# First loads split over two issuing engines, and the start of a small vision tower reordered

## The edit

It touches the start, up to the first attention products, and swaps two products after it.

- ScalarE issues nine of the first loads, SyncE seven, interleaved; the second tile's patches come in two halves, the base rows of the last three tiles in two loads, and SyncE goes on to the later loads only when the four attention weight loads have landed.
- Nine products on zeros instead of seven stand before the first embedding.
- The third tile's norm is finished without the fourth's interleaved in it, and VectorE instead of GpSimd makes its low part. The third embedding has a bank of its own.
- The bias added to the base rows of tiles 2 to 4 is made by ScalarE (`bias_rows`) and added by GpSimd, not VectorE.
- The attention weights are split in four pieces instead of two; `qk(0)` waits for each piece by itself, and for the part of the third tile that it reads.
- The first transpose stands inside the fourth embedding, the second and third inside the fifth; `kv(3)` stands ahead of `outer(1)`.

The diff, without the new semaphores and the removed forms of moved helpers:

```diff
-XW_COLUMNS = [(0, 0, D), (D, D + MAIN, TAIL), (D + TAIL, D, MAIN), (2 * D, 2 * D, D + EXPERTS)]
-XW_SPLITS = [(0, 2 * D), (2 * D, D + EXPERTS)]
+XW_COLUMNS = [(D + TAIL, D, MAIN), (D, D + MAIN, TAIL), (0, 0, D), (2 * D, 2 * D, D + EXPERTS)]
+XW_SPLITS = [(D + TAIL, MAIN), (MAIN, 2 * TAIL), (0, MAIN), (2 * D, D + EXPERTS)]
...
+THIRD_COLS = COLS["base"][0] + 4 * D
...
+PIECES = (2, 2, 1, 1, 1)
...
-WARMING = 7
+WARMING = 9
...
+        def load_small(queue, a, b, sem_):
+            queue.dma_start(small_sb[:, a:b], small[:, a:b]).then_inc(sem_, 16)
+
+        def load_patches(queue, t, i=0):
+            a, n = TILES[t]
+            w = PATCH_K * n // PIECES[t]
+            a = PATCH_K * a + w * i
+            queue.dma_start(patch_sb[:, a:a + w], patches[:, a:a + w]).then_inc(s_patch[t][i], 16)
+
+        def load_patch_w(queue, i):
+            w = PATCH_K * D // PIECES[0]
+            queue.dma_start(patch_sb[:, PATCH_K * T + w * i:PATCH_K * T + w * (i + 1)],
+                            patch_w_in[:, w * i:w * (i + 1)]).then_inc(s_patch_w[i], 16)
+
+        def load_xw(queue, i):
+            to, at, n = XW_COLUMNS[i]
+            queue.dma_start(xw_raw[:, :, to:to + n], x_w[:, :, at:at + n]).then_inc(s_xw[i], 16)
+
...
-            load_patch_w(0)
-            load_first_patches(0)
-            load_patch_w(1)
-            load_first_patches(1)
-            load_small(0, BASE_COLS, s_first)
-            load_patches(1)
-            load_patches(2)
-            load_small(BASE_COLS, FIRST_COLS, s_second)
-            load_patches(3)
-            for to, at, n in XW_COLUMNS:
-                sp.dma_start(xw_raw[:, :, to:to + n], x_w[:, :, at:at + n]).then_inc(s_xw, 16)
-            load_patches(4)
-            load_small(FIRST_COLS, SMALL_COLS, s_small)
+            load_patch_w(sp, 0)
+            load_patch_w(sp, 1)
+            load_patches(sp, 1, 0)
+            load_patches(sp, 2)
+            load_patches(sp, 3)
+            load_xw(sp, 2)
+            load_xw(sp, 3)
+            for i in range(len(XW_COLUMNS)):
+                sp.wait_ge(s_xw[i], 16)
+            load_small(sp, FIRST_COLS, SMALL_COLS, s_small)
...
+        embed_bank = [0, 1, 4, 0, 1]
...
+            def embed(t, ks=range(PATCH_K)):
...
+                per = PATCH_K // PIECES[t]
+                if t >= 3 and ks[0] == 0:
+                    pe.wait_ge(s_h, t - 2)
                 tile = patch_sb[:, PATCH_K * a:PATCH_K * (a + n)].rearrange("p (k t) -> p k t", k=PATCH_K)
...
+                for k in ks:
+                    if k % per == 0:
+                        if t == 0:
+                            pe.wait_ge(s_patch_w[k // per], 16)
+                        pe.wait_ge(s_patch[t][k // per], 16)
+                    last = pe.matmul(ps[0:n, embed_bank[t], 0:D], tile[:, k, :], patch_w[:, k, :],
                                      start=(k == 0), stop=(k == PATCH_K - 1))
-                last.then_inc(s_embed, 1)
+                if ks[-1] == PATCH_K - 1:
+                    last.then_inc(s_embed, 1)
...
                 a, n = TILES[t % NT]
                 if t == 0:
-                    pe.wait_ge(s_second, 16)
+                    pe.wait_ge(s_third, 16)
                 pe.wait_ge(s_tok_hi, t + 1)
-                pe.wait_ge(s_tok_lo, t + 1)
+                if t == 2:
+                    pe.wait_ge(s_tok_lo_2, 1)
+                else:
+                    pe.wait_ge(s_tok_lo, t if t > 2 else t + 1)
...
-                pe.wait_ge(s_xT, 3 if j == 0 else NT)
+                pe.wait_ge(s_xT, 2 if j == 0 else NT)
                 if j == 0:
+                    pe.wait_ge(s_xT_half, 1)
+                    pe.wait_ge(s_h, 3)
                     pe.wait_ge(s_xw_hi, 1)
-                    pe.wait_ge(s_xw_lo, 1)
-                    pe.wait_ge(s_xw_lo_1, 1)
+                    pe.wait_ge(s_k_lo, 1)
                     pe.wait_ge(s_zero, 1)
                 else:
                     pe.wait_ge(s_qk_summed, 3)
                     pe.wait_ge(s_q_copied, 2)
                 im = slice(HALF_I * j, HALF_I * (j + 1))
                 for i, c in enumerate((D + TAIL, MAIN, 0)):
+                    if j == 0 and i >= 1:
+                        pe.wait_ge(s_xw_hi, i + 1)
+                        pe.wait_ge(s_xw_lo, i)
                     product(ps[:, 4 + i, 0:HALF_I * EVEN], *x_weights(c, c + 128),
...
-                    pe.wait_ge(s_xw_hi, 2)
+                    pe.wait_ge(s_xw_hi, 4)
                     pe.wait_ge(s_xw_lo, 3)
                     pe.wait_ge(s_h, NT)
...
-            embed(3)
+            embed(3, range(0, 3))
             turn(0)
-            embed(4)
+            embed(3, range(3, PATCH_K))
+            embed(4, range(0, 2))
             turn(1)
+            embed(4, range(2, 5))
             turn(2)
+            embed(4, range(5, PATCH_K))
...
+            kv(3)
             outer(1)
-            kv(3)
...
-                    for i in range(3):
-                        last = act.activation(x1T[:, i, first:end, 0:TOK],
-                                              turned[:, i, k:k + w].rearrange("p (m t) -> p m t", t=TOK), ACT.Copy)
+                    def images(first, end, k, w):
+                        return act.activation(x1T[:, :, first:end, 0:TOK],
+                                              turned[:, :, k:k + w].rearrange("p i (m t) -> p i m t", t=TOK), ACT.Copy)
+
+                    if first < HALF_I < end:
+                        early = (HALF_I - first) * TOK
+                        images(first, HALF_I, k, early).then_inc(s_xT_half, 1)
+                        last = images(HALF_I, end, k + early, w - early)
+                    else:
+                        last = images(first, end, k, w)
                     if k + w < n:
...
+            def high_xw(i):
+                c, n = XW_SPLITS[i]
+                for to, at, w in XW_COLUMNS:
+                    if to < c + n and c < to + w:
+                        act.wait_ge(s_xw[XW_COLUMNS.index((to, at, w))], 16)
+                act.activation(xw_hi[:, :, c:c + n], xw_raw[:, :, c:c + n], ACT.Copy).then_inc(s_xw_hi, 1)
+
+            load_patches(act, 0, 0)
+            load_patches(act, 0, 1)
+            load_small(act, 0, BASE_COLS, s_first)
+            load_patches(act, 1, 1)
+            load_small(act, BASE_COLS, THIRD_COLS, s_second)
+            load_small(act, THIRD_COLS, FIRST_COLS, s_third)
+            load_xw(act, 0)
+            load_xw(act, 1)
+            load_patches(act, 4)
             act.wait_ge(s_idle, 1)
             act.activation(sig_g[:, 0, 0:1], idle[:, 0:1], ACT.Sigmoid)
+            act.wait_ge(s_first, 16)
+            for t in range(2, NT):
+                act.activation(bias_rows[:, t - 2, :], col("b"), ACT.Copy,
+                               scale=col("token_is_patch")[:, t:t + 1]).then_inc(s_bias_rows, 1)
             high_of(0)
-            act.wait_ge(s_xw, 16 * len(XW_COLUMNS))
-            for c, n in XW_SPLITS:
-                act.activation(xw_hi[:, :, c:c + n], xw_raw[:, :, c:c + n], ACT.Copy).then_inc(s_xw_hi, 1)
+            high_xw(0)
+            high_xw(1)
+            high_xw(2)
             high_of(1)
             take_xT(0)
             high_of(2)
             take_xT(1)
             take_xT(2)
+            high_xw(3)
             high_of(3)
             high_of(4)
             copy_q(0)
...
-            def low_xw(c, n, i):
-                low(xw_lo[:, i, c:c + n], xw_raw[:, i, c:c + n], xw_hi[:, i, c:c + n], s_xw_lo)
+            def low_xw(i):
+                c, n = XW_SPLITS[i]
+                pool.wait_ge(s_xw_hi, i + 1)
+                low(xw_lo[:, :, c:c + n], xw_raw[:, :, c:c + n], xw_hi[:, :, c:c + n], s_xw_lo)
+
+            def base_of(t):
+
+                n = TILES[t][1]
+                pool.wait_ge(s_second if t < 4 else s_third, 16)
+                pool.wait_ge(s_bias_rows, t - 1)
+                pool.tensor_tensor(base[0:n, t, :], base[0:n, t, :], bias_rows[0:n, t - 2, :], ALU.add).then_inc(s_base_pool, 1)
 
             pool.wait_ge(s_zero, 1)
             root_of(0)
+            base_of(2)
             root_of(1)
+            base_of(3)
             low_tok(0)
             root_of(2)
-            pool.wait_ge(s_xw_hi, 1)
-            low_xw(*XW_SPLITS[0], 0)
+            base_of(4)
             low_tok(1)
+            low_xw(1)
+            low_xw(2)
             root_of(3)
-            low_tok(2)
+            low_xw(3)
             root_of(4)
-            pool.wait_ge(s_xw_hi, 2)
-            low_xw(*XW_SPLITS[1], 0)
             low_tok(3)
-            low_xw(*XW_SPLITS[1], 1)
             low_tok(4)
             scale_q(0)
 
...
                 if old is not None:
                     dve.wait_ge(s_dve, c_at)
                     y_at = mark(dve.tensor_tensor(root[0:k, old, 4:5], root[0:k, old, 3:4], g, ALU.mult))
-                    if old >= 3:
-                        dve.wait_ge(s_tok_lo, old - 2)
+                    if old == 5:
```

(58 more changed lines are left out.)

## What the kernel has to compute

```python
# x: [16, 3, 96, 96]; 36 patches of 768 values and one class token: 37 rows of 192 an image, 592 in all
h = concat(cls, patches @ W + b + pos)                      # embedding
q, k, v = split(layernorm(h) @ w_qkv.T)                     # 12 heads of 16
q, k = q / sum_tokens|q|, k / sum_tokens|k|                 # L1 norm over an image's 37 tokens
h = h + (q @ (k.T @ v)) @ w_proj.T + b_proj                 # per image and head
h = h + moe(layernorm(h))                                   # 16 experts of 96, top 4 in 2 of 4 groups,
                                                            # and a shared expert of 192
```

## Where the time went without the edit

| | before |
|---|---|
| Median time | 118.86 us |
| The profiled execution's own time, its span in the trace | 118.82 us, 117.0 us |
| TensorE matmul busy, share of the span | 108.6 us, 93% |
| TensorE's share of the chain that ended last | 82% |
| VectorE, ScalarE, GpSimd busy | 51.8, 46.6, 60.2 us |
| Stretch 4.0 to 8.5 us: matmul busy, loads | 2.84 of 4.50 us, 325 GB/s |
| Stretch 8.5 to 17.2 us: matmul busy, loads | 8.70 of 8.70 us, 390 GB/s |
| Stretch 17.2 to 19.4 us: matmul busy, loads | 0.53 of 2.20 us, 315 GB/s |
| Granted TensorE clock | 1.00 in every stretch |

### Its profile

How to read it: one execution, slowest core, us unless ns; L and a number is a source line. 1 busy time by engine, 2 the same in 40 slices (tenths; PEclk the granted TensorE clock), 3 DMA queues, 4 the chain that set the end, 5 groups by cost and what they waited for, 6 DMA issues and landing times.

```text
span 117.0 us, 2195 instructions
## 1 busy us (share of the span) xinstructions
PE 108.6 (93%) x758; PEld 100.2 (86%) x758; DVE 51.8 (44%) x178; ACT 46.6 (40%) x114; POOL 60.2 (51%) x99
## 2 busy tenths in 40 slices
PE   6959985998999999999999999999999999999990
PEld 2449974987899798897889999999999999999980
DVE  0046999617701395879627199213111111111431
ACT  5000555563564404357596777324313131111100
POOL 8201686509599626445414603399995949423000
PEclk9999999999999999999999999999999999999999
DMA  3999999400006660000003300468994000000005
GB/s 102 295 364 369 395 407 343 206 10 3 0 3 182 185 179 0 0 6 0 0 0 59 120 6 16 150 228 236 262 257 117 0 0 0 6 0 0 0 0 155
DMA packets 6940, 13.63 MB, mean 117 GB/s; under 512 B 1377, under 2 KB 3330, under 8 KB 6802
## 3 DMA queue, kind: packets, MB, share of 16 engines
q1 hardware_dynamic: 6930, 13.50, 36.6%
HBM read 13.01 MB, written 0.49 MB: 115 GB/s over the span
## 4 chain that ended last, share of the span: by engine, by line
PE 82%; DVE 5%; DMA 5%; issue 2%; SPq 2%; ACT 2%; DVEq 0%; ACTq 0%
PE ps L382 41%; PE ps L589 19%; PE ps L407 7%; PE ps L487 5%; DMA patch_sb<-in_patches 5%; PE ps L469 4%; PE ps L423 2%; PE ps L504 2%; DVE h_tok L1049 1%; DVE stats L998 1%; SPq L301 1%; SPq L306 1%; PE ps L389 1%; ACT x1T L689 0%; DVE h_tok L1238 0%
## 5 line engine op out<-in xcount | busy, mean ns | idle before, releaser
L382 PE MATMUL ps<-x1T,moe_hi 128*128 128x256 f32 (+3 forms) x168 | 40.6, 310 | 0.3 <-DVE hid L1132 0.2
L382 PE MATMUL ps<-x1T,moe_lo 128*128 128x256 f32 (+3 forms) x112 | 32.5, 298 | 0.0
L382 PEld LDWEIGHTS ps<-x1T,moe_hi 128*128 128x128 f32 (+1 forms) x168 | 28.2, 185 | 1.2 <-issue 0.4
L847 POOL TENSOR_TENSOR moe_lo<-moe_raw,moe_hi 128x512 fp32r<-128x512 f32 (+1 forms) x14 | 17.4, 1253 | 15.0 <-ACT moe_hi L703 15.0
L589 PE MATMUL ps<-patch_sb,hid 128*128 128x192 f32 (+3 forms) x140 | 24.7, 326 | 0.0
L747 ACT ACTIVATE wide<-ps,small_sb 128x336 f32<-128x336 f32 (+2 forms) x23 | 11.9, 516 | 27.7 <-PE ps L382 27.6
L1132 DVE SCALAR_TENSOR_TENSOR wide<-ps,small_sb,wide 128x256 f32<-128x256 f32 (+1 forms) x18 | 9.4, 521 | 29.7 <-PE ps L382 29.1
L589 PEld LDWEIGHTS ps<-patch_sb,hid 128*128 128x128 f32 (+3 forms) x140 | 22.1, 182 | 0.2
L382 PEld LDWEIGHTS ps<-x1T,moe_lo 128*128 128x128 f32 (+1 forms) x112 | 20.7, 185 | 0.1
L860 POOL TENSOR_TENSOR root<-root,half_power 128x1 f32<-128x1 f32 (+1 forms) x10 | 5.5, 553 | 14.3 <-DVE root L1010 14.3
L407 PEld LDWEIGHTS ps<-patch_sb 128*128 128x128 f32 (+1 forms) x60 | 9.7, 186 | 3.2 <-DMA patch_sb<-in_patch_w 2.4
(11 more groups left out here) (103 smaller groups left out, 153.3 us busy)
## 6 DMA issues: line engine op xcount, KB each, us to landing
moe_raw<-in_moe_w SPq DMA_DIRECT2D x7, 512.0 KB, 3.5
patch_sb<-in_down_w SPq DMA_DIRECT2D x1, 1344.0 KB, 6.2
patch_sb<-in_patches SPq DMA_DIRECT2D x3, 384.0 KB, 5.9
patch_sb<-in_patch_w SPq DMA_DIRECT2D x2, 288.0 KB, 3.7
patch_sb<-c_dram SPq DMA_DIRECT2D x2, 222.0 KB, 3.4
xw_hi<-c_dram SPq DMA_DIRECT2D x2, 222.0 KB, 4.6
c_own<-c_dram SPq DMA_DIRECT2D x2, 222.0 KB, 5.1
small_sb<-in_small SPq DMA_DIRECT2D x1, 422.5 KB, 6.0
```

Of the source, the lines that this page charges most:

```text
L382: last = pe.matmul(o, a, b, start=(i == 0), stop=(i == len(terms) - 1))
L847: pool.tensor_tensor(o, x, hi.bitcast(f32), ALU.subtract).then_inc(done, 1)
```

## Measured

New time over old: 1.0114, so slower.

| | before | after |
|---|---|---|
| Median time | 118.98 us | 120.47 us (120.14 to 120.48) |
| Ratio after/before, 95% interval | | 1.0114 [1.0075, 1.0153] |
| Span of the profiled execution | 117.0 us | 118.3 us |
| TensorE matmul busy | 108.6 us, 93% | 109.5 us, 93% |
| TensorE's share of the chain that ended last | 82% | 67% |

The median of before is 118.98 us here, over the times taken beside those of after as well.

What follows compares the result with a forecast made beforehand. The prediction took TensorE to bound the start. 2.3 us saved up to the first attention product and 0.4 us from the exchanged state product, less about 0.5 us of waits, made -2.2 us: 116.6 us, range 115.6 to 118.0.

Steps and rivals of the forecast that it cites:

- The embeddings begin at about 5.0 us: Start of TensorE's work: two more warm-up products cost 2 x 0.45 us, so the embeddings begin at about 5.0 us.
- The loads, issued from two engines, then stay ahead: Embeddings on TensorE: without waits for patches, the third embedding ends at about 11.3 us instead of 12.6, 1.3 us gained.
- The third norm alone: Third tile, sum to end of normed rows: 4.06 us shrinks by 1.2 us, with VectorE making the low part.
- The first attention product at 17.1 us: First attention product on TensorE: begins at about 17.1 us, 2.3 us earlier than 19.39 us.
- The floor of 16.7 us: TensorE's start: 60 records and three transposes from 5.0 us cannot end before about 16.7 us.
- About 0.5 us should come back as waits: Fourth tile's norm, later relative to TensorE, and value products needing the last weight piece: about 0.5 us lost again.
- The exchanged state product: Swapped state product on TensorE, where 0.44 us was idle before: 0.4 us more gained.
- The way to the other side: Attention weights land late, ScalarE stands before their high parts, the chain to the first attention product grows 3.5 us: 120.1 us.

## Afterwards

### Why the prediction was wrong

It forecast 116.6 us, a gain of 2.2 us, and the kernel takes 120.47 us against 118.98. **The main cause is that VectorE was held up by GpSimd on the very chain that was to be shortened:** a product of one column in the third tile's norm lasts 2.59 us instead of 0.2 to 0.3, exactly until an unbroken run of five GpSimd operations ends (16.92 and 16.91 us). With GpSimd's order altered, so that it is idle at that moment, the product took 0.22 us and the kernel 119.27 us, 1.2 us of the 1.5 us lost. With a wait that cut the run short the product took 1.22 us (119.58 us); with one operation of 0.72 us added to the run it took 3.27 us (121.51 us, part of it probably a clock that fell afterwards). So the hold accounts for most of the loss against before. That the forecast gain stays out even without it has a second cause, waits that come back behind the first attention product: with GpSimd's order altered and the loads put back as well, that product came 1.93 us earlier than before and the kernel still took 118.84 us.

Step by step:

- **"The embeddings begin at about 5.0 us."** They began at 4.79 us, and in three other profiles of kernels with loads from two engines at 5.09 to 5.54 us; in the two latest TensorE waited 0.38 and 0.79 us for patches there.
- **"The loads, issued from two engines, then stay ahead": 1.3 us at the third embedding.** It was 0.4 us (the third tile's sum at 12.28 instead of 12.68 us). The forecast's own terms, 5.0 us and 36 records of 0.17 us, give 11.1 and not the 11.3 us that it used; the larger miss is that the loads did not stay ahead. TensorE waited 0.88 us, until 9.05 us, for the second half of the second tile. By then the two queues had moved, in the DMA view of the kernel after from 0 to 9.05 us (queue, kind, packets, MB, share):

```profile
q1 hardware_dynamic: 734, 1.59, 49.8%
q10 hardware_dynamic: 694, 1.06, 32.5%
```

  The first is SyncE's. Its weights and patches through the fourth tile are 2 x 288 + 192 + 2 x 384 KB, 1.57 MB: by these bytes both later tiles had come in beside the half tile that TensorE was waiting for on ScalarE's queue. The order of need held within each queue and not between them. The Trainium skill, page "DMA: Bandwidth & Descriptors", section "Queues, rings and completion order", says that each DMA engine goes round-robin between the queues that have work; these two rows agree, in that both queues moved beside each other. With the loads put back on SyncE alone, in the earlier order, the wait was 0.39 us, the sum came at 12.04 us and the kernel took 120.02 us. That this part costs about 0.4 us is likely, the medians differ so as the change stands (120.47 to 120.02) and with GpSimd's order altered too (119.27 to 118.84), but each pair's intervals overlap.
- **The third norm alone, 1.2 us less from the sum to the normed rows.** This is the step that failed and turned the sign. The forecast counted the fourth tile's steps between as a loss and put a wait for GpSimd at nothing. In the kernel before those steps fill time in which VectorE could hardly have gone on: GpSimd works at a subtraction from 14.50 to 15.61 us, and the product, which comes at 15.33 us, ends at 15.63. The chain from the sum to the end of the normed rows grew from 4.06 to 5.44 us (12.28 to 17.72). With only the third norm finished first, and all else as before, it went from 3.68 to 3.57 us up to the start of the normed rows, since two products were held for 0.95 and 0.47 us. GpSimd's run is made of base rows that the change moved there from VectorE, the second tile's low part and two of the four weight pieces.
- **The first attention product at 17.1 us.** It was 19.67 us. With GpSimd's order altered and the loads put back it was 17.46 us, close to the forecast. The floor of 16.7 us for TensorE's own work was not reached there, although the embeddings began at 4.55 us and not at 5.0.
- **"About 0.5 us should come back as waits", the rest of what is saved up to the first attention product reaching the end.** The fourth norm does start later, as forecast, but the size was far too small. From the first attention product to the first state product the kernel before takes 5.67 us (19.39 to 25.06), the kernel after 7.25 us (19.67 to 26.92): 1.58 us come back. With GpSimd's order altered and the loads put back it is 7.93 us (17.46 to 25.39): 2.26 us come back and eat the 1.93 us gained, and that kernel takes 118.84 us, as long as before. The traces name the waits (there 0.98 us for the fourth tile's split rows, then 0.35 and 0.37 us); how much of them is VectorE's order and how much GpSimd's queue wasn't tried and stays open.
- **The exchanged state product, 0.4 us.** From the first state product to the fifth value product before takes 6.38 us (25.06 to 31.44), after 5.85 us (26.92 to 32.77): 0.53 us, close to the forecast. The fifth value product of the kernel before:

```profile
31.44 0.44 PE L382 MATMUL ps<-xw_hi,x1T 128*128 128x384 f32 x1
```

- **The way to the other side: attention weights that land late, 120.1 us.** The measured time is near this one by accident. In the kernel after ScalarE makes the high parts of the first three weight pieces straight behind the first tile's high part, without a wait for a load:

```profile
12.30 1.01 ACT L789 ACTIVATE xw_hi<-xw_raw 128x256 fp32r<-128x256 f32 x3
```

The sum of the measured steps is +0.28 to the first attention product, +1.58 to the first state product, -0.53 behind it: +1.33 us, and the spans differ by 1.3 us.

### What to carry to other kernels

Before a step on VectorE is brought forward, look at what GpSimd does at the new moment: a tiny product that reads two operands from SBUF can wait for several GpSimd operations on end (2.59 us over five here), so work moved from VectorE to GpSimd may come back as a wait on the chain. An interleaved neighbour that looks like a delay may be filling such a wait. It also has a deadline of its own: follow the next tile to the point where TensorE wants it. Loads spread over two queues need their order checked across the queues, since a later load on one goes beside an earlier one on the other.

### What the runs showed of the hardware

VectorE's product was held over several GpSimd operations, until the run's end:

| kernel | product starts, lasts | product ends | GpSimd's run ends |
|---|---|---|---|
| after | 14.33, 2.59 us | 16.92 | 16.91 |
| wait that breaks the run | 15.12, 1.22 us | 16.34 | 16.33 |
| one more operation | 14.67, 3.27 us | 17.94 | 17.92 |
| loads put back | 14.09, 2.59 us | 16.68 | 16.66 |
| GpSimd idle at that time | 14.81, 0.22 us | 15.03 | (idle 14.78 to 15.14) |

The Trainium skill, page "SBUF — State Buffer", section "Who interferes with whom", says that a VectorE instruction with two SBUF inputs contends with a GpSimd instruction that reads SBUF. The same page of the Trainium skill, section "SBUF: two separate sides", says that whichever starts first gets the ports that the two engines share for its whole instruction. The traces agree that it waits; they differ on how long: it was held over five instructions in the kernel after. It isn't always so. With the third norm alone in the kernel before it came in between two operations, at 16.64 us, with the next GpSimd operation listed from 16.57 us. In the kernel before itself it ended at 15.63 us, when a subtraction ended at 15.61 and the next operation is listed from 15.57. In the kernel after, a later product ended at 22.82 us, between operations that end at 22.80 and start at 22.76. All four holds over several operations began 0.07 us after the same GpSimd addition, that of the last base rows, but the hold of the third norm alone began as long after another one. What lets VectorE in stays open.

An addition that takes one input from PSUM was not held: in the kernel before, the fourth tile's sum kept its 0.35 us in the middle of a GpSimd subtraction (VectorE, then GpSimd).

```profile
14.67 0.35 DVE L1041 TENSOR_TENSOR h_tok<-ps,small_sb 128x192 f32<-128x192 f32 x1
```

```profile
14.50 1.11 POOL L847 TENSOR_TENSOR xw_lo<-xw_raw,xw_hi 128x384 fp32r<-128x384 f32 x1
```

TensorE's granted clock stayed at 1.00 after an idle stretch of 1.50 us in the kernel after, and fell to 0.50 (1.2 GHz) after one of 2.18 us in the kernel with one more GpSimd operation.
